# A Mamba, attention and FFN block: the first 512 tokens taken alone ahead of the scans, attention's ends reordered

**Profiler page.** The page is one execution under the profiler, slowest core; times in us unless marked ns, Lnnn a source line. Parts: engine busy times, 40 slices in busy tenths (PEclk is TensorE's granted clock), DMA queues, the critical chain, the costliest instruction groups (busy, mean ns, idle before and its releaser), DMA issues. The chain is left out here.

```text
span 646.5 us, 10705 instructions
## 1 busy us (share of the span) xinstructions
PE 527.5 (82%) x3424; PEld 417.8 (65%) x3424; DVE 558.6 (86%) x813; ACT 485.7 (75%) x936; POOL 490.5 (76%) x471
## 2 busy tenths in 40 slices
PE   4755987886879889888998998768897798888775
PEld 3324855575766657766675777646875678677764
DVE  3075999998799999979998988999999759999983
ACT  1347968999897899989899998979894544665341
POOL 2011999879889987999998799998998485778532
PEclk9987899999899999999999979899799978999875
DMA  5150524221343323133333224443320000001011
GB/s 162 37 156 1 163 98 115 78 89 62 103 152 101 112 79 86 63 121 129 121 118 87 76 62 121 134 129 102 97 68 2 0 1 2 2 17 33 18 33 32
DMA packets 39803, 51.08 MB, mean 79 GB/s; under 512 B 5250, under 2 KB 18884, under 8 KB 39748
## 3 DMA queue, kind: packets, MB, share of 16 engines
q1 hardware_dynamic: 38612, 50.38, 25.7%
q10 hardware_dynamic: 1136, 0.02, 0.1%
HBM read 47.77 MB, written 2.62 MB: 78 GB/s over the span
## 5 line engine op out<-in xcount | busy, mean ns | idle before, releaser
L465 POOL TENSOR_TENSOR hC<-h,c_all 128x512 f32<-128x512 f32 x254 | 341.8, 1367 | 51.2 <-issue 29.6
L1394 PE MATMUL p_y<-ident,hC 128*128 128x128 f32 x1024 | 158.2, 280 | 24.4 <-POOL hC L465 17.3
L634 ACT ACTIVATE dA<-delta,a_neg 128x512 f32<-128x512 f32 x256 | 168.1, 713 | 11.2 <-DVE h L960 11.1
L960 DVE TENSOR_TENSOR_SCAN h<-dA,h_last,p_tr 128x512 f32<-128x512 f32 x128 | 156.2, 1259 | 11.4 <-PE p_tr L1380 8.6
L625 ACT ACTIVATE duB<-duT,b_tok 128x256 f32<-128x256 f32 x384 | 162.8, 498 | 2.5 <-PE p_tr L1380 2.4
L960 DVE TENSOR_TENSOR_SCAN h<-dA,p_tr 128x512 f32<-128x512 f32 x128 | 149.7, 1200 | 13.1 <-ACT dA L634 8.4
L1394 PEld LDWEIGHTS p_y<-ident,hC 128*128 128x128 f32 x1024 | 121.4, 144 | 53.2 <-POOL hC L465 32.7
L1380 PE MATMUL p_tr<-ident,duB 128*128 128x128 f32 x768 | 120.8, 284 | 30.5 <-ACT duB L625 18.3
L1380 PEld LDWEIGHTS p_tr<-ident,duB 128*128 128x128 f32 x768 | 91.7, 146 | 69.0 <-issue 37.6
L1297 PE MATMUL p_a<-xnT,w_conv 128*128 128x512 f32 x128 | 63.3, 595 | 0.0
L900 DVE TENSOR_TENSOR p_tr<-z_exp,b_all 128x512 f32<-128x512 f32 x64 | 57.2, 894 | 0.0
(11 more groups left out here) (193 smaller groups left out, 848.4 us busy)
## 6 DMA issues: line engine op xcount, KB each, us to landing
c_all<-bc_scratch SPq DMA_DIRECT2D x128, 256.0 KB, 3.2
b_all<-bc_scratch SPq DMA_DIRECT2D x32, 256.0 KB, 3.6
x_in<-in_L_attn_a_x_dram SPq DMA_DIRECT2D x4, 512.0 KB, 4.7
x_res<-in_L_attn_a_x_dram SPq DMA_DIRECT2D x8, 256.0 KB, 4.2
out_dram<-ob SPq DMA_DIRECT2D x7, 256.0 KB, 2.3
h<-in_L_attn_a_conv_w_dram SPq DMA_DIRECT2D x1, 512.0 KB, 6.2
bc_scratch<-xdbl SPq DMA_DIRECT2D x4, 128.0 KB, 3.2
h<-in_L_attn_a_W_in_dram SPq DMA_DIRECT2D x1, 256.0 KB, 5.0
```

What stands on the lines that cost most here:

```text
L465: pool.tensor_tensor(hC[:, k, :], h[:, k, :], c_all[:, q % NC, :], ALU.mult).then_inc(s_hC, 1)
L634: nc.scalar.activation(dA[:, q % NQ, dt, :], delta[:, first:first + HALF], ACT.Exp, scale=a_neg[:, dt * NS + i:dt * NS + i + 1]).then_inc( ...
L960: nc.vector.tensor_tensor_scan(h[:, k, :], dA[:, q % NQ, dt, :], p_tr[:, k, :], h_last[:, v - HU:v - HU + 1] if half else 0.0, ALU.mult, A ...
L1394: last = nc.tensor.matmul(p_yT[:, at:at + P], hC[:, k, t * P:(t + 1) * P], ident[:, :], is_transpose=True, start=(v % HU == 0 and t % 2 == ...
```

**Old kernel.**

| What | Value |
|---|---|
| Median time, range | 656.02 us, 653.84 to 656.48 |
| Profiled execution | 648.54 us, its span 646.5 us |
| VectorE busy | 558.6 us, 86% |
| TensorE busy | 527.5 us, 82% |
| GpSimd busy | 490.5 us, 76% |
| ScalarE busy | 485.7 us, 75% |
| First slice of 16 us: VectorE, ScalarE, TensorE, GpSimd busy | 30%, 10%, 40%, 20% |

**Computes.**

```python
# x is (4, 1024, 128); four sequences of 1,024 tokens
def mamba(x):                                  # D_INNER 256, D_STATE 16, 4 taps
    xs, res = split(x @ W_in, 2)
    u = silu(causal_depthwise_conv(xs) + conv_b)
    dt, Bm, Cm = split(u @ W_x, [64, 80])
    delta = softplus(dt @ W_dt + b_dt)
    h = exp(delta * A) * h + delta * Bm * u    # per token, 256 x 16 states
    y = sum_n(h * Cm) + u * D
    return (y * silu(res)) @ W_out

def attention(x):        # attends over the 4 sequences at each token, 16 heads of 8
    logits = q @ k.T * scale
    pos = reverse_cumsum(sigmoid(logits))      # at most 4, so knots 0..4
    logits += interpolate(q @ pos_emb, pos)
    return softmax(logits) @ v @ Wo + bo

def ffn(x):
    return tanh(x @ weight @ aux1 @ aux2 + bias)

x = x + mamba(layernorm(x))
x = x + ffn(layernorm(x))
x = x + attention(layernorm(x))
x = x + ffn(layernorm(x))
```

**Change tried.**

- The first sequence's load, layer norm, convolution, projections, softplus and du are taken by halves of 512 tokens. Only what the first half's scans need comes first; the rest of the second half and the gates go into the first turn, whose table `AT_START` also moves the second sequence's preparation. The taps' load has a semaphore of its own, and small weights are issued ahead of `x_res`.
- In attention the cap-and-multiply results go to a new tile `cs` whose innermost axis holds the five terms to be summed; before, these terms lay 256 elements apart in `cl`.
- Around the first attention tiles, the last `out`, layer norm, `hT` and FFN half come after the first logits and scores; in the drain, `normal` of tile 6 comes before `residual_end(0)`, and `out_end(1)` before the transposes of tile 6.
- The diagonal matrices of rstd are made by four per-block `tensor_scalar` instead of one broadcast `tensor_tensor`.

```diff
@@ jobs ahead of the first turn
-                return ["xnT0", "xnT1", "xs0", "xs1", "xs2", "xs3", "xdbl0", "xdbl1", "bt0", "bt1", "z0", "z1", "z2", "z3",
-                        "gate0", "gate1", "gate2", "gate3", "duT0", "duT1"]
+                return ["xnT0", "xs0", "xs1", "xnT1", "xdbl0", "bt0", "z0", "z1", "xs2", "xs3", "duT0", "duT1", "xdbl1", "bt1", "z2", "z3",
+                        "gate0", "gate1", "gate2", "gate3"]
...
+        AT_START = {**AT, "bt1_first": 0, "z2_first": 1, "z3_first": 3, "gate_first": (4, 5, 6, 7), "xnT0": 8, "xnT1": 9, "xs0": (10, 11, 12, 13),
+                    "xs1": (14, 15, 16, 17), "duT2": 19, "duT3": 19, "xs2": (20, 21, 22, 23), "xs3": (24, 25, 26, 27), "ln1": (18, 19), "rstd1": 21,
+                    "norm1": (25, 27), "z_out_first": (6, 8), "delta_first": (14, 15), "du_first": (16, 17)}
@@ SyncE
-            sp.dma_start(x_in[:, :, :], xf[:, 0]).then_inc(s_xin, 16)
+            sp.dma_start(x_in[:, 0:TPH, :], xf[:, 0, 0:TPH]).then_inc(s_xfirst[0], 16)
             sp.dma_start(w_in, W_in).then_inc(s_w0, 16)
-            sp.dma_start(tap_row, conv_w.rearrange("d k -> (d k)").partition_broadcast(P)).then_inc(s_w0, 16)
+            sp.dma_start(tap_row, conv_w.rearrange("d k -> (d k)").partition_broadcast(P)).then_inc(s_taps, 16)
+            sp.dma_start(x_in[:, TPH:TT, :], xf[:, 0, TPH:TT]).then_inc(s_xfirst[1], 16)
@@ ScalarE
+            def softplus_first(c):
+                cols = slice(c * HALF, (c + 1) * HALF)
+                for dt in range(DT):
+                    act.wait_ge(s_zmin, made(0, dt, c))
+                    nc.scalar.activation(z_exp[:, dt, cols], z_exp[:, dt, cols], ACT.Exp).then_inc(s_zexp, 1)
+                for dt in range(DT):
+                    act.wait_ge(s_zexp, made(0, dt, c))
+                    nc.scalar.activation(z_exp[:, dt, cols], z_exp[:, dt, cols], ACT.Ln, bias=1.0).then_inc(s_zln, 1)
...
+                    if b == 0:
+                        if q == 3:
+                            bt_out(-1, 1)
+                        for k in range(4):
+                            if min((AT["gate_first"][k] + LEAD + 1) // 2, NSH) == q:
+                                gate_out(-1, k)
+                        if q == 8:
+                            softplus_first(1)
@@ VectorE: diagonals
-                return nc.vector.tensor_tensor(r_diag[:, a, half, :], ident[:, :].unsqueeze(1).to_broadcast([P, TPH, P]),
-                                               rstd[:, a, half].unsqueeze(2).to_broadcast([P, TPH, P]), ALU.mult)
+                for j in range(c * TPH, (c + 1) * TPH):
+                    last = nc.vector.tensor_scalar(r_diag[:, a, j, :], ident[:, :], rstd[:, a, j:j + 1], None, ALU.mult)
+                return last
@@ VectorE: attention's logits
-                ca = cl[:, 0:NB, :].rearrange("p m (a r) -> p (m a) r", r=NB)
-                nc.vector.tensor_tensor(ca, ca, p_tr[:, 3, NB * NH:NB * PW].unsqueeze(2).to_broadcast([P, NB * NB * NH, NB]), ALU.mult).then_inc(c_pread, 1)
+                nc.vector.tensor_tensor(cs[:, :, 0:NB].rearrange("p (a r) m -> p m a r", r=NB), cl[:, :, :].rearrange("p m (a r) -> p m a r", r=NB),
+                                        p_tr[:, 3, NB * NH:NB * PW].rearrange("p (m a) -> p m a", m=NB).unsqueeze(3).to_broadcast([P, NB, NB * NH, NB]),
+                                        ALU.mult).then_inc(c_pread, 1)
...
-                link(nc.vector.tensor_reduce(lf, cl[:, :, :].rearrange("p m x -> p x m"), AX.X, ALU.add))
+                link(nc.vector.tensor_reduce(lf, cs[:, :, :], AX.X, ALU.add))
@@ TensorE, ahead of the first turn
             pe.wait_ge(s_w2, 16 * NW2)
             nc.tensor.matmul(p_tr[:, 0, 0:DM], f_a1, f_wT, start=True, stop=True).then_inc(s_pprep, 1)
+            for tap in range(TAPS):
+                do_xs(-1, 2, tap)
             pe.wait_ge(s_prep, 4)
             nc.tensor.matmul(p_tr[:, 1, 0:DM], f_pT, f_a2, start=True, stop=True).then_inc(s_pprep, 1)
             nc.tensor.matmul(p_tr[0:1, 0, HALF // 2:HALF // 2 + DM], bv_col[:, :], w_o[:, :], start=True, stop=True).then_inc(s_pprep, 1)
+            for tap in range(TAPS):
+                do_xs(-1, 3, tap)
+            for k in range(2):
+                do_duT(-1, k)
...
@@ TensorE, attention's steps
-                if j == 0:
-                    do_hT(NB, 1)
-                    for part in range(2):
-                        do_ffn(NB, 1, part)
                 if begun(j, 2):
                     turn4(xn4, c_xn[1], c_t3, j - 2, (c_e2, j) if ends(j, 2) else (c_e1, j + 2))
                 if not ends(j, 1):
                     scores(j + 1)
                     project_p(j + 1)
+                if j == 0:
+                    do_hT(NB, 1)
+                    for part in range(2):
+                        do_ffn(NB, 1, part)
```

More of the change, by code:

```diff
@@ L265, in begun, with made @@
             return j >= back
+        def made(b, dt, c=1):
+            return 2 * c + dt + 1 if b == 0 else DT + b * DT + dt + 1
         def half_of(b, c):
@@ L334, in store_c, with store_first @@
                 sp.dma_start(bc_scratch[turn + 1], xdbl[R:XD, :]).then_inc(s_cst_dram, 16)
+            def store_first(c):
+                wait_emptied(sp, -1, f"xdbl{c}")
+                cols = slice(c * HALF, (c + 1) * HALF)
+                sp.dma_start(bc_scratch[0, :, cols], xdbl[R:XD, cols]).then_inc(s_cst_dram, 16)
             def sp_turn(b):
-                sp.wait_ge(s_cst_dram, 16 * b + 16)
+                sp.wait_ge(s_cst_dram, 16 * b + 32 if b else 16)
                 for q in range(NSH):
                     half, i = q // NS, q % NS
+                    if b == 0 and q == NC:
+                        store_first(1)
+                    if b == 0 and q == NS:
+                        sp.wait_ge(s_cst_dram, 32)
                     sp.wait_ge(s_hC, hC_by(b, 2 * (q - NC) + 1) + HC0)
@@ L347, in sp_turn @@
                         load_x_res(b - 1, 1)
-                    if q == 10 and b + 2 < NB:
+                    if q == (16 if b == 0 else 10) and b + 2 < NB:
                         wait_full(sp, b, "xnT1")
@@ L380, in _ @@
                 sp.dma_start(emb[hd * HD:(hd + 1) * HD, :], pos_emb[0, :, 0:NKNOT]).then_inc(s_w2, 16)
-            store_c(-1)
+            for c in range(2):
+                load_x_res(0, c)
+            wait_full(sp, -1, "xnT1")
+            load_x_in(1)
+            store_first(0)
             for b in range(NB):
@@ L417, in rstd1, with rstd1_first @@
             def rstd1(b):
-                pool.wait_ge(s_var[0], b + 1)
+                pool.wait_ge(s_var[0], b + 2)
                 pool.tensor_scalar(var_eps[:, 0, :], mv[:, 0, :, 1], EPS, None, ALU.add).then_inc(s_ve[0], 1)
-                pool.wait_ge(s_ve[0], b + 1)
+                pool.wait_ge(s_ve[0], b + 2)
                 pool.tensor_tensor(rstd[:, 0, :], var_eps[:, 0, :], neg_half[:, :], ALU.pow).then_inc(s_rstd[0], 1)
+            def rstd1_first(c):
+                half = slice(c * TPH, (c + 1) * TPH)
+                pool.wait_ge(s_var[0], c + 1)
+                pool.tensor_scalar(var_eps[:, 0, half], mv[:, 0, half, 1], EPS, None, ALU.add).then_inc(s_ve[0], 1)
+                pool.wait_ge(s_ve[0], c + 1)
+                pool.tensor_tensor(rstd[:, 0, half], var_eps[:, 0, half], neg_half[:, half], ALU.pow).then_inc(s_rstd[0], 1)
             def rstd2(b, c):
@@ L485, in pool_turn @@
                         attn_rstd(0, 0, first=True)
-            rstd1(0)
+            for c in range(2):
+                rstd1_first(c)
             rstd1(1)
@@ L597, in silu_u, with silu_first @@
                     nc.scalar.activation(ud, ud, ACT.Silu).then_inc(s_u, 1)
+            def silu_first(c, dt):
+                wait_emptied(act, -1, f"xs{2 * c + dt}")
+                ud = u[:, 0, dt, c * HALF:(c + 1) * HALF]
+                nc.scalar.activation(ud, ud, ACT.Silu).then_inc(s_u, 1)
+            def softplus_first(c):
+                cols = slice(c * HALF, (c + 1) * HALF)
+                for dt in range(DT):
[4 more added lines that the diff above has]
+                    nc.scalar.activation(z_exp[:, dt, cols], z_exp[:, dt, cols], ACT.Ln, bias=1.0).then_inc(s_zln, 1)
             def silu_gate(b):
@@ L706, in act_turn @@
                     wait_emptied(act, b, "duT1")
-            for c in range(2):
-                xnT_out(-1, c)
+            xnT_out(-1, 0)
+            act.wait_ge(s_w1, 16 * NW1)
+            nc.scalar.activation(a_exp[:, :], a_log[:, :], ACT.Exp).then_inc(s_aexp, 1)
+            for k in range(2):
+                xs_out(-1, k)
+                silu_first(0, k)
+            xnT_out(-1, 1)
             act.wait_ge(s_wconv, 1)
             nc.scalar.activation(w_gate[:, :], p_tr[:, 2, DI:2 * DI], ACT.Copy).then_inc(s_wgate, 1)
-            for k in range(4):
+            bt_out(-1, 0)
+            softplus_first(0)
+            for k in range(2, 4):
                 xs_out(-1, k)
[L714 to L719, removed]
```

(113 more changed lines are left out.)

46 lines of the change are left out of this document (19 added, 27 removed).

**Effect.** Slower: a run takes 0.82% more time than it did.

The change made the kernel slower. Over 20 executions each, in runs where both kernels were timed, the kernel before took 651.48 us (median) and the changed one 658.2 us: a ratio of 1.0082, with a 95% interval of 1.0059 to 1.0105. The forecast was 635 us, about 3% less than the 656 us known then.

The account below looks back on a forecast made before the run. The prediction took one chain through all engines to bound the start and VectorE to bound attention's tiles. Start 14, sum layout 4, attention order 2 and drain 1 made 21 us less than 656: 635 us, between 626 and 645.

Parts of the forecast that it names:

- block by block diagonals: Diagonal matrices of rstd, made per block: claimed to cost or give next to nothing.
- The order of attention's first tiles: Around attention's first scores: moving hidden-state product and FFN half away gives about 3 us, of which 1 returns later.
- The first turn: First turn of scans: takes in gate copies, half the softplus, table loads and VectorE work; charged 7 us.
- The head start: Ahead of the scans: first scan near 39 us instead of 59.78 us, 21 us earlier; net 14 us less.
- The sum's new layout: Attention's eight tiles: five-term sum 2.39 to 1.8 us, product may gain 0.1 us; 0.5 us per tile, 4 us.
- The drain: Attention's drain at the end: its new order gives about 1 us.

**Why the prediction was wrong.**

**The main cause: the block by block diagonals, which the prediction took to cost next to nothing.** Each set of four 128x128 diagonal matrices of rstd was made by four instructions instead of one of 128x512. With this one edit undone in the changed kernel the ratio to the kernel before went from 1.0082 to 0.99, and with it alone in the kernel before it went to 1.0182: about 12 us by the ratios both ways, more than the whole measured loss of 0.8%. The prediction gave no reason for putting this term at nothing. By the work alone it is small (one instruction of 0.67 us against four of 0.28 us when nothing else runs); what counts is what stands beside it. In the turns GpSimd multiplies states by C in back-to-back instructions of about 1.3 us. VectorE's timeline in the third turn of the changed kernel, and GpSimd's beside it:

```profile
389.20 4.50 DVE L913 TENSOR_SCALAR r_diag<-ident,rstd 128x128 f32<-128x128 f32 x4
393.62 3.61 DVE L1037 TENSOR_TENSOR_SCAN h<-dA,h_last,p_tr 128x512 f32<-128x512 f32 x3
...
388.65 1.28 POOL L463 TENSOR_TENSOR xs<-x_res,ffn_t 128x512 f32<-128x512 f32 x1
389.88 3.73 POOL L490 TENSOR_TENSOR hC<-h,c_all 128x512 f32<-128x512 f32 x3
```

Four diagonals take 4.50 us there, the first 0.81 us and the other three 1.31, 1.30 and 1.31 us: after each one that gets through, the next waits out a whole GpSimd instruction. Each of the four ends 0.08 to 0.09 us after one of GpSimd's has ended. Not every one is held: of the 64 in the changed kernel 23 took over 1.2 us and 33 under 0.3 us. The same point of the kernel before:

```profile
391.64 1.56 DVE L865 TENSOR_TENSOR r_diag<-ident,rstd 128x512 f32<-128x512 f32 x1
```

One instruction waits once. It took 0.67 us before the scans and 1.56 us here. VectorE's whole time on the diagonals was 19.5 us before and 40.2 us after, and VectorE is the engine that binds the turns; of these 20.7 us some 12 were seen in the kernel's time. A rival reading was that only tensor_scalar is held like this. With four small tensor_tensor in its place the group took 41.2 us and the kernel was 2.2% slower than before, so it is the number of instructions. This agrees with the Trainium skill, "SBUF — State Buffer", section "SBUF: two separate sides", by which VectorE and GpSimd take a shared pair of ports as an exclusive lock for a whole instruction, also when a VectorE instruction with two SBUF inputs meets a GpSimd instruction that reads SBUF. The tensor_tensor here and GpSimd's product are such a pair.

**The order of attention's first tiles: predicted to give 2 us net, it cost about 6.** With the old order in the changed kernel the ratio fell from 1.0082 to 0.9992. The prediction took the FFN half out of the way of tile 1's scores, and so far it held: in the kernel before, TensorE began that half's matmuls after GpSimd had finished the products for tile 1's scores (at 521.05 us), and the scores came behind them, at 526.86 us.

```profile
515.47 5.58 POOL L498 TENSOR_TENSOR qk<-qT,kT 128x512 f32<-128x512 f32 x4 [2.79 <-ACT kT L748]
...
522.27 1.85 PE L1285 MATMUL p_a<-r_diag,x_res 128*128 128x128 f32 x8
```

With the new order tile 1's logits start 32.7 us after the last scan where the diagonals are whole, against 35.6 us in the kernel before (one trace each; the two other traces with the old order and whole diagonals have 35.5 and 39.7 us); in the changed kernel itself the slow diagonals took that back, and it is 35.8 us. What the prediction missed is when the moved work becomes ready and what stands behind it. VectorE now makes that half's diagonals only after tile 0's values, 31.4 us after the last scan instead of 22.0 us, and in TensorE's program order tile 0's transposes, tile 3's projections and tile 2's scores still come behind the FFN half that needs them. TensorE stands idle for 7.85 us until these diagonals are there, and ScalarE and VectorE behind it. In the 13.4 us from 531.0 us on its granted clock is 0.50, and the other trace with the new order has it halved there for as long; with the old order no stretch of halved clock there is longer than 6.8 us. The waits of the changed kernel in that step:

```profile
PE p_a L1375 <- DVE r_diag L913: 7.9, 1, 7.9
POOL xs L463 <- ACT ffn_t L581: 7.7, 1, 7.7
DVE sm L1243 <- ACT lg L784: 5.1, 1, 5.1
...
DVE c_stats L1045 <- POOL xs L463: 2.7, 1, 2.7
```

VectorE, which is busy for 40.95 of 43.7 us over three later tiles, stands still for 5.1 and 2.7 us here. These 7.8 us are most of what the step grew by: from tile 1's logits to tile 2's it is 22.6 us, where the kernel before takes 14.0 us. The new order made the diagonals of that half a link that TensorE waits for, and with them broken into blocks that link was 4.47 us instead of the 1.75 us of the kernel before.

**The first turn: charged with 7 us for the moved work, it gave back 14.3 us.** The head start was nearly as forecast: 18.2 us instead of 21. Of the missing 3 us, 2.4 stand in the convolution: its 16 matmuls took 9.38 us and not 7, because the first six of them started 0.85 to 0.99 us apart and the later ones about 0.43 us. The granted clock reads 1.00 over all of them, so the trace doesn't say why. With only the start changed, and diagonals, layout and attention as before, the first scan came 17.2 us earlier, the first turn was 11.7 us longer, and the kernel was 0.8% faster (0.9919, interval 0.9873 to 0.9966): about 5 us, where the prediction had 14 (21 us of head start less the charge of 7 us). The prediction added busy times and asked which engine is full, and left out new waits. Two of them were on VectorE, the engine that it said was at 29.79 of 30 us: 4.6 us for the third sequence's input, whose load had been put later than the work that reads it, and 3.2 us for the last sum of the first half. VectorE's busy time in this turn, with only the start changed, rose by 4.3 us (104.75 to 109.05 us), close to the 4.6 us that the prediction named, and ScalarE's by 7.4 us (100.42 to 107.86 us), close to its 7 us. With the load issued earlier the first wait was gone, and the second quarter of the turn took 31.8 us instead of 35.8 us; the whole turn was only 2.1 us shorter, as its first quarter ran at a lower granted clock (0.79 against 0.88) and took 2.8 us more. The other 2.6 us of the 14.3 came with the rest of the change: the diagonals of this turn took 7.9 us in place of 2.5 us with the start alone, and the second and third quarters are 1.8 and 0.7 us longer. With the diagonals whole again in the changed kernel these two quarters are as with the start alone (35.9 and 30.5 us).

**The sum's new layout: predicted to give 0.5 us for each tile, it gave nothing.** The direction was right for the sum over five terms, forecast at 1.8 us, whose cost fell to 1.49 us. But the two instructions that write the new layout paid for it. The kernel before has these for each of eight tiles:

```profile
L1138 DVE TENSOR_REDUCE lg<-cl x8: 2360/2388/2406, 514.7 to 619.6; 128x256 f32<-128x1280 f32 x8
...
L1135 DVE TENSOR_TENSOR cl<-cl,p_tr x8: 1209/1210/1210, 513.4 to 618.3; 128x1024 f32<-128x1024 f32 x8
...
L1131 DVE TENSOR_TENSOR cl<-p_tr,base x8: 423/424/425, 513.1 to 617.9; 128x256 f32<-128x256 f32 x8
```

and the changed kernel has these (ns, least, median and most):

```profile
L1227 DVE TENSOR_REDUCE lg<-cs x8: 1485/1486/1487, 520.5 to 632.1; 128x256 f32<-128x1280 f32 x8
...
L1222 DVE TENSOR_TENSOR cs<-cl,p_tr x8: 1981/2006/2060, 518.3 to 630.0; 128x1024 f32<-128x1024 f32 x8
...
L1219 DVE TENSOR_TENSOR cs<-p_tr,base x8: 615/624/631, 517.8 to 629.6; 128x256 f32<-128x256 f32 x8
```

Reading side by side saves 902 ns, and writing at a step of five elements costs 796 and 200 ns: 4,022 ns became 4,116 ns. From one tile's logits to the next it is 14.5 us in the middle tiles before, and 14.5 to 14.7 us after. No run had the layout alone, so this is read from the traces. The prediction had the write as possibly a little faster (its own two terms, 0.6 and 0.1 us, would have made 0.7 us for a tile and not 0.5). The Trainium skill, "SBUF — State Buffer", section "Door 1: The DMA port swizzle", states that accesses which cross to a new 16-byte line pay a penalty; a step of 20 bytes crosses at every element, and the trace agrees on the write's side as on the read's.

**The drain: predicted 1 us, about 3.5 us in the traces.** From the last tile's first logits instruction to the end it is 30.0 us before, 30.1 us with the start alone, 26.4 us in the changed kernel and 26.0 us in the changed kernel with the old order around attention's first tiles. All five traces with the old drain have 29.6 to 30.3 us, the three with the new one 26.0 to 27.4 us. The windows of that stretch, before and after, differ in the granted clock too (0.66 and 0.79), and with it in TensorE's busy time (18.99 and 15.42 us). No run had the drain alone, so how much is due to the order itself and how much to the clock is not shown.

**Do the parts add up?** In us worked out from the timed ratios: the start alone 5.3 us less, the diagonals about 12 us more, the order about 6 us more, which is 12.7 us more; the drain's 3.5 us less makes 9 us more. Measured were 5.3 us more (0.82% of 651.48 us). The difference of about 4 us is within what the intervals of three ratios, each 0.3 to 0.5% to either side, leave open. Set against the forecast of 21 us less, the diagonals are the largest miss (12 us), then the start (9 us), the order (8 us) and the sum's layout (4 us); the drain gave more than forecast.

**What to carry to other kernels.**

Where VectorE and GpSimd both read from SBUF without a pause, count VectorE's instructions, not only their elements: here each of these could wait out one GpSimd instruction, so one long instruction beats four short ones even where the four cost little more alone. When work is moved off the critical path, look up what now stands behind it in every engine's program order, and that what it reads is loaded by then; a sum of busy times shows neither. A layout that helps the reader is paid for by the writer, so sum both.

**What the runs showed of the hardware.**

- A 128x128 fp32 tensor_scalar or tensor_tensor on VectorE took 0.27 to 0.28 us alone, and 1.3 (tensor_scalar) or 1.35 us (tensor_tensor) when GpSimd was multiplying 128x512 tiles without a gap, one instruction of 1.26 us after another. The 128x512 tensor_tensor took 0.67 us alone and up to 1.77 us beside GpSimd.
- GpSimd's own instructions were not longer for it: the mean of its product with C was 1,367 ns before and 1,357 ns after.
- Reading the five terms of a sum 4 bytes apart instead of 1,024 took the sum from 2.39 to 1.49 us; writing 1,024 elements 20 bytes apart instead of side by side took the product from 1.21 to 2.01 us.
- After TensorE had stood idle for 7.85 us in the changed kernel's first attention tiles, the granted clock was 0.50 for 13.4 us; the FFN half's 8 matmuls that ran in it took 2.08 us, against 1.16 us in the kernel before.
